# Edge sums of a graph network: VectorE's mixing work of a step is issued behind the weighting of the step's rows

## What was changed

In every iteration VectorE's share of the mixer is issued behind `weigh` instead of ahead of it. It holds for both layers.

```diff
@@ -854,9 +854,9 @@
                         add(p5)
                     if H > 1 and OWN * i < NT:
                         v.memset(m.acc[:, OWN * i:min(OWN * (i + 1), NT), 0:W], 0.0).then_inc(own_in, OWN)
-                    side.vector(v, i)
                     if valid(p3):
                         weigh(p3)
+                    side.vector(v, i)
                     for of, p, turn in ((tile_of, i + 3, 5), (block_of, i + 2, 6), (slot_of, i - 1, 1)):
                         if i % LOAD == turn and valid(p):
                             of(p)
```

## What the kernel has to compute

```python
# second layer
a1 = jnp.einsum('nhd,hd->nh', ft, attn_l)
a2 = jnp.einsum('nhd,hd->nh', ft, attn_r)
e = jax.nn.leaky_relu(a1[src] + a2[dst], negative_slope=0.2)
m = jax.ops.segment_max(e, dst, num_segments=n)
ex = jnp.exp(e - m[dst])
s = jax.ops.segment_sum(ex, dst, num_segments=n)
msg = ft[src] * (ex / s[dst])[:, :, None]
out = jax.ops.segment_sum(msg, dst, num_segments=n)      # the edge sums
...
x = x + gnn(layernorm(x)) + mix(layernorm(x))            # the mixer's work fills the edge sums' idle time
x = x + ffn(layernorm(x))                                # experts
```

## Where the time went without the edit

| | before |
|---|---|
| median of the runs | 1849.54 us |
| the profiled execution, its own time | 1850.46 us |
| its span | 1848.8 us |
| TensorE busy | 1520.8 us (82%) |
| VectorE busy | 1159.5 us (63%) |
| GpSimd busy | 1009.8 us (55%) |
| ScalarE busy | 644.4 us (35%) |
| gathers of the first edge sums | 68.8 to 561.6 us |
| gathers of the second edge sums | 995.1 to 1487.0 us |
| mean granted TensorE clock | 0.921 |

### Its profile

The page is one execution under the profiler, slowest core; times in us unless marked ns, Lnnn a source line. Parts: engine busy times, 40 slices in busy tenths (PEclk is TensorE's granted clock), DMA queues, the critical chain, the costliest instruction groups (busy, mean ns, idle before and its releaser), DMA issues. The chain is left out here.

```text
span 1848.8 us, 33348 instructions
## 1 busy us (share of the span) xinstructions
PE 1520.8 (82%) x9468; PEld 1263.0 (68%) x9468; DVE 1159.5 (63%) x3311; ACT 644.4 (35%) x2160; POOL 1009.8 (55%) x1093
## 2 busy tenths in 40 slices
PE   5488898888988968999945887888888867899991
PEld 4366666677775657999823775776667656799991
DVE  7588887766775663222174987789888888412114
ACT  4422222223324553332234434443323236432330
POOL 4477777777771003555403777777777732255540
PEclk9699999999998979999967999999999995999996
DMA  6533343333440056677563444444444303677767
GB/s 139 147 107 105 104 107 105 106 107 108 107 107 21 1 191 197 212 210 212 161 161 101 109 109 109 110 109 109 108 109 109 107 24 114 198 216 210 209 191 217
DMA packets 148022, 244.17 MB, mean 132 GB/s; under 512 B 53398, under 2 KB 83397, under 8 KB 147587
## 3 DMA queue, kind: packets, MB, share of 16 engines
q0 software_dynamic: 48384, 134.19, 26.6%
q1 hardware_dynamic: 97335, 106.27, 19.8%
q10 hardware_dynamic: 2124, 1.54, 0.4%
HBM read 210.48 MB, written 31.21 MB: 131 GB/s over the span
## 5 line engine op out<-in xcount | busy, mean ns | idle before, releaser
L683 POOL DMA_INDIRECT es_rows<-table,eall x784 | 746.4, 952 | 326.3 <-issue 238.2
L703 PE MATMUL bank<-es_msg,es_one 128*125 128x264 f32 x976 | 256.7, 408 | 75.7 <-DVE es_msg L826 75.7
L703 PE MATMUL bank<-es_rows,es_won 128*125 x976 | 262.8, 415 | 47.3 <-DVE es_won L823 47.3
L703 PEld LDWEIGHTS bank<-es_msg,es_one 128*125 128x125 f32 x976 | 178.8, 193 | 113.1 <-DVE es_msg L826 84.5
L1407 DVE TENSOR_TENSOR xT<-bank,xT 128x256 f32<-128x256 f32 x112 | 47.5, 424 | 327.5 <-PE bank L1258 327.5
L703 PEld LDWEIGHTS bank<-es_rows,es_won 128*125 128x125 f32 x976 | 186.5, 201 | 80.0 <-issue 52.2
L766 ACT ACTIVATE es_oneT<-bank 125x512 bf16<-125x512 f32 x244 | 144.2, 591 | 266.3 <-PE bank L722 264.0
L1301 ACT ACTIVATE xT<-bank,ffn_b1s 128x128 f32<-128x128 f32 x448 | 128.1, 369 | 299.7 <-PE bank L1248 299.7
L1248 PE MATMUL bank<-ffn_xbT,ffn_w 128*128 128x128 f32 x1792 | 219.5, 276 | 0.0
L1258 PE MATMUL bank<-ffn_w,xT 128*128 x896 | 211.7, 379 | 0.0
L1248 PEld LDWEIGHTS bank<-ffn_xbT,ffn_w 128*128 128x128 f32 x1792 | 210.3, 193 | 0.1
(11 more groups left out here) (448 smaller groups left out, 2331.2 us busy)
## 6 DMA issues: line engine op xcount, KB each, us to landing
ffn_w<-in_L_ffn_W SPq DMA_DIRECT2D x112, 512.0 KB
es_rows<-table,eall POOLq DMA_INDIRECT x784
ffn_w<-yrows SPq DMA_DIRECT2D x16, 560.0 KB
ffn_w<-in_L_ffn_W SPq DMA_DIRECT2D x2, 4096.0 KB
xrows<-acc SPq DMA_DIRECT2D x10, 560.0 KB
table<-acc SPq DMA_DIRECT2D x5, 577.5 KB
table<-acc SPq DMA_DIRECT2D x5, 564.4 KB
xT<-yrows SPq DMA_DIRECT2D x4, 560.0 KB
```

The costliest lines, as they stand in the source:

```text
L683: pool.indirect_dma_start(rows[:, q % R, w, :], None, m.table[H], bass.IndirectOffsetOnAxis(ap=m.eall[:, at:at + 1], axis=0)).then_inc(gat ...
L703: ins = pe.matmul(sum_banks[p % 2][0:P, 0:W], left, right, start=(w == 0), stop=(w == BW - 1))
```

## On the chip

Change in run time: -0.71%.

The kernel after the change took 1837.81 us (median of four runs, 1834.45 to 1840.98), the kernel before, on the same chip, 1850.05 us (1849.04 to 1850.73). The ratio is 0.9929 with a 95% interval of 0.9914 to 0.9945: 12.2 us faster.

What follows compares the result with a forecast made beforehand. Gathers bound most of both edge sums, a two-iteration loop the second's last 200 us. Its 24 pairs would give 22 us, capped at some 16, taken as 15.5: 1834 us, range 1829 to 1844.

Steps and rivals of the forecast that it cites:

- the pair should shrink to about 7.6 us: Last 200 us of the second layer's edge sums: the two-iteration loop of 8.49 us falls to about 7.6; 24 give 22 us.
- The gain is capped at some 16 us by the gathers: End of second edge sums: gathers end at 1486.95, last block's work at about 1496 instead of 1512.5; 15.5 us taken.
- In the first layer I expect nothing: First layer's edge sums: the gathers stay the bound, so no gain from the new order.
- The way to slower: Weighting waits for L753 behind L2108 on ScalarE; VectorE stays the bound, 0.2 us later 25 times: 1854 us; chance of slower 0.03.

## Review

### Why the prediction was right, and where its sizes were off

**The main cause.** In the last 200 us of the second layer's edge sums one loop over two iterations set the pace: the weighting of the rows, TensorE's sums and its mixing, ScalarE's tanh, VectorE's three mixing instructions that stand behind the wait for it, the next weighting. The change takes VectorE's three instructions out of it. The loop went from 8.49 to 7.70 us, and its 24 rounds from 203.6 to 188.6 us: 15.0 us, which is all of the 14.7 us by which the stage got shorter. With the new order in those iterations alone (25 output tiles in the last part of the second layer) the kernel took 1834.3 us against 1849.95, a gain no smaller than the full change's 12.2 us.

**That it is a loop and not an idle wait filled.** The prediction counted on VectorE's work between tanh and weighting, and not on its 0.9 us wait for the tanh. Two runs show it. With the wait and its instruction kept ahead of the weighting and only the two additions (0.66 us) behind it, the loop was 7.83 us and the kernel 1835.2 us. With one addition (0.33 us) left out of the old order, the loop was 8.16 us and the kernel 9.1 us faster, though VectorE still waited 1.0 us in each round. Both loops are 8.49 less what was taken out.

**The term "the pair should shrink to about 7.6 us" was off by a tenth of a microsecond.** It came out at 7.70, so a round saves 0.79 us and not 0.9, and 24 rounds could save 19.0 us and not 22. The prediction had the weighting start 0.24 us behind the start of ScalarE's weights (L753), 1448.49 to 1448.73. In the new order it starts 0.34 us behind it (1446.33 to 1446.67). In the old one, in an iteration without mixing, it is 0.33 us, which could have been read from these rows of the kernel before:

```profile
1444.26 0.20 ACT L753 ACTIVATE bank<-es_z 128x32 f32<-128x32 f32 x1 [2.36 <-DVE es_z L852]
...
1444.59 1.22 DVE L826 TENSOR_TENSOR es_msg<-es_rows,bank 128x1024 f32<-128x1024 f32 x1 [0.17 <-ACT bank L753]
```

The rest of the round, from TensorE's sums to L753, is 6.08 us in both orders.

**"The gain is capped at some 16 us by the gathers" was too tight, and had the limit in the wrong place.** The forecast had the rounds catch up with the gathers and the last block's own work set the end, about 9 us behind its last gather. In the kernel after, the last gather ended at 1489.98 us, and VectorE first used the rows of that block 5.0 us later, without having waited for them:

```profile
1494.97 0.19 DVE L846 TENSOR_TENSOR es_z<-es_rows,es_near 128x32 f32<-128x32 f32 x1 [0.21 <-issue]
```

Where VectorE did wait for a block, it began 2.05 to 2.13 us behind the end of a gather (9 of the 10 such waits from 1210 us on). So the last block lay ready for some 2.9 us, and behind 1320 us VectorE waited for no block at all: the gathers did not set the end. From that first use to the end of the last sums (1499.53) it was 4.56 us, so the last block's work is some 6.6 us and not 9, and by that estimate the cap is about 19 us and not 16.

What the gathers cost fell in single rounds well ahead of the end. Three rounds were longer than 7.70 us (8.08, 9.25 and 9.37), and a fourth 7.90, together 3.8 us; the other 20 ran at the loop's own pace, to the end. In the round of 9.25 us VectorE stood waiting for a gathered block, as this row of the kernel after shows (the last figure is the wait):

```profile
1320.17 0.19 DVE L846 TENSOR_TENSOR es_z<-es_rows,es_near 128x32 f32<-128x32 f32 x1 [1.51 <-ACTq L776]
```

In the next one, of 9.37 us, TensorE ran at a lower clock. By stretch, the busy time of each engine and then the granted clock, DMA share and GB/s:

```profile
1313.00:1323.00 10.00, 7.72 (x53) 6.12 (x51) 8.11 (x21) 3.28 (x12) 7.56 (x9) 1.00 0.41 110
1323.00:1333.00 10.00, 9.56 (x51) 7.51 (x52) 8.03 (x22) 2.55 (x10) 7.56 (x9) 0.83 0.39 109
1333.00:1343.00 10.00, 9.56 (x63) 7.49 (x62) 9.48 (x28) 2.97 (x13) 7.56 (x9) 1.00 0.43 110
```

The mean of 0.83 between two stretches at 1.00 says that for part of these 10 us TensorE was granted the lower of its two levels, 1.2 GHz instead of 2.4. It came right behind 1.45 us in which TensorE's sums waited for the weighting, and that round was 1.7 us longer. But the wait alone doesn't bring the clock down. Here are the same sums in the kernel after and then in the kernel with the new order for the output tiles alone:

```profile
1322.91 3.36 PE L703 MATMUL bank<-es_msg,es_one 128*125 128x264 f32 x8 [1.45 <-DVE es_msg L826]
...
1321.04 2.05 PE L703 MATMUL bank<-es_msg,es_one 128*125 128x264 f32 x8 [1.45 <-DVE es_msg L826]
```

The wait is the same; in the second kernel the clock stayed at 1.00 and the next round took 7.71 us. Of five traces with a wait of 1.44 to 1.57 us in this place the clock fell in two, and in the kernel before, with a wait of 1.24 us in each round, it held 1.00 over the whole 203.6 us. What makes the difference wasn't found. Nor did the clock decide the stage: in the kernel with the new order for the output tiles alone VectorE waited for gathered blocks two more times instead (0.45 and 0.86 us), and its 24 rounds took 188.3 us, against 188.6. So the gathers do take back 3 to 4 us once the loop is shorter, in the middle of the stretch. The pace of the other rounds is set by the rest of the loop, TensorE and ScalarE: with one addition less on VectorE in the new order the loop stayed at 7.70 us, with VectorE waiting for ScalarE's weights, and the stage ended only 1.1 us earlier.

That the estimate of the gain in this stage came close (14.7 us, where 15.5 was taken) owes something to chance: 24 rounds of 0.79 us less are 19.0 us, and less 3.8 us that is 15.2, near a cap that was worked out another way.

**"In the first layer I expect nothing" missed a small cost.** The forecast took the gathers' own pace as fixed. The first layer's edge sums took 502.7 us after the change and 501.9 before. With the new order there alone they took 503.5 us, and the kernel 1.2 us more than before (ratio 1.001, interval 1.0 to 1.0019). The last section shows where it most likely comes from: single gathers that take longer beside VectorE.

**The rest of the gap to 1834 us can't be told from scatter.** The stage gave 14.7 us, and the kernel 12.2 by the medians. In the profiled execution of the kernel after, what follows the second edge sums took 337.4 us against 334.3 before, at a granted clock of 0.86 against 0.87. In the other traces of new and old orders that part took 333.3 to 336.7 us, with 336.7 in one of the old order. The four runs of the kernel after spread over 6.5 us. Why the clock there differs from run to run wasn't tried.

**The way to slower** that the prediction gave, that weights standing behind the tanh on ScalarE only move the wait, came true in part: the weighting is now released by them in each round. But VectorE's own wait for them is 0.2 us or less in the rounds at the loop's pace, where its wait for the tanh had been 0.9 us, and it was not VectorE that set the pace, so nothing was lost by it.

### What to carry to other kernels

An engine that is idle for a tenth of the time can still be on the path. Follow one round from an instruction to its next instance and list what stands in series; work that nobody in the round waits for belongs behind the instruction that somebody does wait for, even when there is no less of it. A saving of 0.33 us in a round was worth 9 us in one order and about 1 us in the other, so the loop has to be found again after each change. When a pipeline draws level with its supplier, waits for the supplier come back one at a time, well before the end; here they and what followed took back 3.8 of 19 us. And a low clock in one round is no explanation until traces with the same wait and no low clock have been looked for.

### What the runs showed of the hardware that wasn't expected

GpSimd's indirect gathers took about 0.95 us each, but most of those that took longer began while a certain kind of VectorE instruction ran. From the kernel before, a gather beside the scaling L1867 of the first layer's mixer, and its neighbour without one:

```profile
183.27 0.94 POOL L683 DMA_INDIRECT es_rows<-table,eall  x1 [0.30 <-issue]
184.36 0.68 DVE L1867 TENSOR_TENSOR mix_kv<-mix_kv,mix_rs 125x512 f32<-125x512 f32 x1
184.51 1.35 POOL L683 DMA_INDIRECT es_rows<-table,eall  x1 [0.30 <-issue]
```

and beside the addition of the bias, L2151:

```profile
1440.48 0.42 DVE L2151 TENSOR_TENSOR xs<-xs,w_bproj 125x256 f32<-125x256 f32 x1
1440.56 1.16 POOL L683 DMA_INDIRECT es_rows<-table,eall  x1 [0.31 <-issue]
```

Both are tensor_tensor instructions that read two tensors from SBUF. The weighting (L823, L826) reads one of its two from PSUM and stretches no gather: in the kernel before 163 gathers began while it ran, and none took over 1.0 us. Nor did the short logit steps (L846 and L850, 0.19 us) stretch one to over 1.0 us, though they read two tensors from SBUF. In the first layer's trace of before, 10 of 392 gathers took over 1.0 us, 9 of them beside L1867. With the new order there alone it was 18, 16 of them beside that instruction, and the time above 0.95 us per gather rose from 2.9 to 4.8 us: with VectorE's mixing behind the weighting, its start falls more often just ahead of a gather. These 1.9 us are most of the 2.5 us by which the first layer's gathers got longer in that trace. That they are the 1 to 2 us that the first layer lost is likely, since there the gathers set the pace, but no run took them away. For L2151 a run shows it as a cause: in the second layer of the kernel after, 14 of 392 gathers took over 1.0 us, 12 of them beside L2151, and 3.0 us in all went above 0.95; with that addition left out and all else equal, it was 2 and 0.7 us. For L1867 it is a coincidence in time, not tried by itself. The gathers over 1.0 us took 1.02 to 1.47 us in these traces, and those beside L1867 and L2151 began 0.06 to 0.45 us after VectorE's instruction.

The Trainium skill, SBUF — State Buffer, section "Who interferes with whom", says that a VectorE instruction with two SBUF inputs contends with a GpSimd instruction that reads SBUF, and not with one that only writes it, and infers that tensor_tensor doesn't hold up the generation of descriptors. By the first half, the traces agree (1.35 and 1.16 us against 0.95). The second half they contradict for this indirect gather, which also reads its row numbers from SBUF; whether it is that read which waits, no run here shows.
